# Attention stage: four matrix chunks a group at first, about two later, and evenly spaced matrix blocks

## The edit

The first 52 chunks go with groups 0 to 12, four to a group; the other 144 go with groups 13 to 80 (before: 7 for every 3 groups up to group 83). The blocks of the dense matrix (10 to 13) take their turns at groups 18, 45, 63 and 81 (before 27, 45, 63 and 88), and blocks 0 to 9 move to fit. A block's parts spread over up to 8 groups instead of 6. VectorE copies a finished tile's sums in the group in which its last chunk is multiplied, after that group's window is added and before the next one-hots are placed; before, it did so at the start of a later group.

```diff
-TURNS = ((0, 12), (1, 21), (10, 27), (2, 33), (3, 39), (11, 45), (4, 51), (5, 57), (12, 63), (6, 69), (7, 75), (8, 84),
-         (13, 88), (9, GA))
+TURNS = ((0, 12), (10, 18), (1, 24), (2, 30), (3, 39), (11, 45), (4, 51), (5, 57), (12, 63), (6, 69), (7, 75), (13, 81), (8, 87),
+         (9, GA))
+CHUNKS_BY = ((0, 0), (13, 52), (81, NC))
...
-                room = min(6, TURNS[n + 1][1] - at)
+                room = min(8, TURNS[n + 1][1] - at)
                 first = at + 2
-                room = room if TURNS[n + 1][1] - at >= 6 else 4 if n + 2 < len(TURNS) else 3
+                room = min(room, 4) if n == NB - 2 else room
                 out += [(n, j) for j in range(NB) if first + j * room // NB == q]
...
             for q in range(GA):
-                if q % 3 == 0 and 0 < q <= 3 * MT:
-                    tile_sums(dve, q // 3 - 1)
                 add(q)
+                for n in chunks_at(q):
+                    if n % CHUNKS == CHUNKS - 1:
+                        tile_sums(dve, n // CHUNKS)
                 if q + 2 < GA:
                     place(q + 2)
...
         def chunks_at(q):
-            return range(7 * q // 3, 7 * (q + 1) // 3) if q < 3 * MT else range(0)
+            def issued(q):
+                for (g, n), (g1, n1) in zip(CHUNKS_BY, CHUNKS_BY[1:]):
+                    if q <= g1:
+                        return n + (n1 - n) * (q - g) // (g1 - g)
+                return NC
+
+            return range(issued(q), issued(q + 1))
```

More of the change, by code:

```diff
@@ L65 @@
 ROW_TOP = 32768.0
-TURNS = ((0, 12), (1, 21), (10, 27), (2, 33), (3, 39), (11, 45), (4, 51), (5, 57), (12, 63), (6, 69), (7, 75), (8, 84),
-         (13, 88), (9, GA))
+TURNS = ((0, 12), (10, 18), (1, 24), (2, 30), (3, 39), (11, 45), (4, 51), (5, 57), (12, 63), (6, 69), (7, 75), (13, 81), (8, 87),
+         (9, GA))
+CHUNKS_BY = ((0, 0), (13, 52), (81, NC))
 KEPT_BACK = 11
-assert MT0 + MT == NT and RAWS * P == MT * BT and 3 * MT == 84
+assert MT0 + MT == NT and RAWS * P == MT * BT
 W_CONV1, W_MLP1, W_MLP2, W_CONV2, W_L1X, W_L1E, W_L1Z, W_L2, W_L3 = 0, 1, 2, 4, 5, 6, 7, 8, 9
```

## The program it belongs to

```python
def _L2_gnn_ref(feat, attention, src, dst, weight, h_bias):   # the attention layer
    h = feat @ weight + h_bias
    m = h[src] * attention
    return jax.ops.segment_sum(m, dst, num_segments=feat.shape[0])
...
for _ in range(K):                                             # the hop layer, K = 3
    h = jax.ops.segment_sum(norm[:, None] * h[src], dst, num_segments=n)
return h @ W + b
...
x = _layernorm(x + _L2_gnn_ref(x, edge_weight1, src, dst, ...), axis=-1)
x = _layernorm(x + _L3_gnn_ref(x, edge_index, L3_gnn_W, L3_gnn_b), axis=-1)
```

## Where the time went without the edit

| | |
|---|---|
| time, median of 3 runs | 7111.65 us (7102.81 to 7114.36) |
| the profiled execution's own time | 7118.79 us |
| its span | 7117.0 us |
| TensorE matmul busy | 5764.6 us (81%) |
| VectorE busy | 3542.4 us (50%) |
| GpSimd busy | 3162.5 us (44%) |
| gathers of the attention stage (L1581), x1209 | 1142.3 us |

### One profiled run, no edit

One profiled execution on the slowest core, in us unless ns is written; L12 is line 12 of the kernel. 1 busy time (PEld: TensorE's weight loads), 2 busy tenths in 40 slices (PEclk: granted clock), 3 DMA queues, 4 the chain that ended last, 5 costly groups with the idle time before them and its releaser, 6 DMA issues. The chain is left out here.

```text
span 7117.0 us, 172259 instructions
## 1 busy us (share of the span) xinstructions
PE 5764.6 (81%) x71345; PEld 4942.9 (69%) x71345; DVE 3542.4 (50%) x5217; ACT 2072.7 (29%) x3367; POOL 3162.5 (44%) x3136
## 2 busy tenths in 40 slices
PE   7999999995577777777775645788888877999999
PEld 6999979994234343333334635778878877999999
DVE  7999962112366666666656873444444443111111
ACT  4777750000245454545545740000000000000000
POOL 2111101004777777777776727766666670000000
PEclk9999999997788888888888977888999989999999
DMA  4444428884466666666657835777777866998998
GB/s 141 181 184 184 184 109 282 277 275 134 123 196 194 196 196 194 194 198 194 196 185 220 244 93 159 225 220 239 247 252 250 262 181 191 293 292 282 296 298 270
DMA packets 816852, 1517.98 MB, mean 213 GB/s; under 512 B 188594, under 2 KB 605624, under 8 KB 803480
## 3 DMA queue, kind: packets, MB, share of 16 engines
q1 hardware_dynamic: 475840, 1155.32, 48.9%
q10 hardware_dynamic: 244952, 252.40, 11.2%
q0 software_dynamic: 95520, 102.15, 6.2%
HBM read 1072.85 MB, written 436.67 MB: 212 GB/s over the span
## 5 line engine op out<-in xcount | busy, mean ns | idle before, releaser
L460 POOL DMA_INDIRECT gath<-tab_l,idx x1664 | 1570.2, 944 | 1003.9 <-issue 977.4
L1581 POOL DMA_INDIRECT gath<-tab_l,idx x1209 | 1142.3, 945 | 510.5 <-issue 360.7
L951 ACT CAST wide<-banks 128x784 uint16<-128x784 f32 x784 | 651.4, 858 | 227.3 <-PE banks L901 227.1
L915 PE MATMUL banks<-feat,wide 128*128 128x129 f16 x9604 | 670.8, 220 | 0.3 <-ACT wide L951 0.3
L2022 PE MATMUL banks<-wide 128*128 128x392 f16 x896 | 310.6, 377 | 442.3 <-DVE wide L2430 395.4
L1744 ACT CAST resid<-banks 128x392 f16<-128x392 f32 x896 | 419.1, 486 | 687.2 <-PE banks L2022 681.7
L915 PEld LDWEIGHTS banks<-feat,wide 128*128 128x128 fp8e4 x9604 | 606.5, 97 | 0.6 <-issue 0.5
L668 ACT ACTIVATE area<-area 128x448 f32<-128x448 f32 x56 | 32.3, 576 | 1885.9 <-DVE area L664 1854.8
L987 PE MATMUL banks<-wide,gath 128*128 128x128 f16 x9604 | 556.2, 220 | 5.0 <-DVE wide L761 2.6
L987 PE MATMUL banks<-wide,oneh 128*128 128x128 f16 x9604 | 552.3, 219 | 0.0
L987 PEld LDWEIGHTS banks<-wide,gath 128*128 128x128 fp8e4 x9604 | 543.5, 98 | 7.0 <-issue 3.7
(11 more groups left out here) (357 smaller groups left out, 10022.9 us busy)
## 6 DMA issues: line engine op xcount, KB each, us to landing
gath<-counts SPq DMA_DIRECT2D x294, 784.0 KB, 4.5
oneh<-counts SPq DMA_DIRECT2D x294, 784.0 KB, 4.6
matrix<-resid SPq DMA_DIRECT2D x224, 784.0 KB
feat<-matrix SPq DMA_DIRECT2D x196, 896.0 KB
counts<-wide SPq DMA_DIRECT2D x98, 1568.0 KB, 5.2
gath<-counts ACTq DMA_DIRECT2D x98, 784.0 KB
area<-counts ACTq DMA_DIRECT2D x98, 784.0 KB
area<-edge_feat SPq DMA_DIRECT2D x128, 448.0 KB
```

Of the source, the lines that this page charges most:

```text
L460: pool.indirect_dma_start(out=to[:, h, c, 0:H], out_offset=None, in_=table[:, :], in_offset=bass.IndirectOffsetOnAxis(ap=idx[:, slot, c:c ...
L915: last = T.matmul(bank[4 + u][:, 0:2 * H + 1], slab[u].bitcast(f8)[:, s * P:(s + 1) * P], rows1[:, s, 0:2 * H + 1], start=(s == 0), stop=( ...
L951: S.copy(to.rearrange("p s (b d) -> p b s d", d=2), banks[:, 2 * (g % 2):2 * (g % 2) + 2, :].rearrange("p b (h n) -> p (b h) n", h=2) [:, ...
L1581: pool.indirect_dma_start(out=near[:, h, c, 0:H], out_offset=None, in_=tab_l2[:, :], in_offset=bass.IndirectOffsetOnAxis(ap=idx[:, slot, c ...
```

## Expected

GpSimd's gathers or TensorE set the attention stage's pace, with 149.9 us of GpSimd waits as ceiling. Third chunks win 110 us, less 10 us for early groups and 10 us for tile copies: net 90 us, 7022 us, range 6980 to 7070.

## On the chip

Faster: a run takes 0.8% less time than it did.

| | before | after |
|---|---|---|
| median | 7112.38 us (4 runs, 7102.81 to 7114.36) | 7055.41 us (4 runs, 7045.56 to 7059.32) |
| ratio after to before | | 0.992, 95% interval 0.9903 to 0.9938 |
| span of the profiled execution | 7117.0 us | 7057.4 us |
| matmul busy, whole kernel | 5764.6 us | 5773.2 us |

The kernel became 57 us faster; 90 us was forecast. To find a gain of 0.8% that is spread over 93 groups, the stage is cut at the same groups in both traces. The next table does that with the start of the near product (L1156 before, L1157 after) of groups 0, 13, 26, 42, 82 and 92; the starts are 4260.9, 4470.3, 4694.9, 5015.9, 5727.4 and 5911.2 us before, and 4259.7, 4472.2, 4704.4, 4976.2, 5692.0 and 5858.1 us after.

A forecast was written before the change was run, and what follows sets the result against it.

The forecast's parts named there:

- The early groups have room for four chunks: Groups 0 to 12: four chunks take about 17 us of TensorE in a 16.2 us group, perhaps 10 us lost.
- A third chunk taken away saves 6.9 us: Three-part groups from 13 on: third chunks fall from 24 to 8, each saving 6.9 us on TensorE, 110 us.
- The 149.9 us in which GpSimd waits for TensorE: Attention stage: GpSimd's waits for TensorE to free a buffer, 149.9 us, are all a better matrix order can win.
- The tile copies: VectorE, between window and one-hots: parts may wait, 10 us; at worst 28 copies expose one-hots, 146 us, 7168 us; slower 0.06.

## Review

### Why the kernel became faster, and by less than forecast

A chunk is here an 896 KB load of the dense matrix with its 28 matmuls, a part a 784 KB load of edge counts with its 49; a group has one near product, on gathered rows, and two, three or four chunks and up to five parts go with it.

**The main cause: chunks went from groups that were full to groups in which TensorE waited for gathers.** In the first 13 groups TensorE had waited 78.8 us for gathers; with 52 chunks in place of 30 it waited 1.6 us, and the groups took 212.5 us instead of 209.4. The granted clock over them rose from 0.74 to 0.84, and their near products took 45.5 us instead of 61.2. That was paid back in groups 13 to 41, with 7 third chunks fewer: 504.0 us instead of 545.6. With the chunk schedule (and the new place of the tile copies) alone and every turn as before, the kernel was 33 us faster (ratio 0.9954, 0.994 to 0.9968), and its groups 13 to 41 took 500.9 us. With all the new turns, but 49 chunks in the first 18 groups and then 7 for every 3 groups, nothing was left of the gain (ratio 0.9994, 0.9979 to 1.0009).

**The second cause: the later end of the turns.** With block 13 at group 81 and block 8 at 87 instead of 8 at 84 and 13 at 88, groups 82 to 91 took 166.1 us instead of 183.7. The end of the stage on GpSimd and TensorE, the last gather and the last near product, before and after:

```profile
5885.94 0.94 POOL L1581 DMA_INDIRECT gath<-tab_l,idx  x1 [0.30 <-issue]
5911.18 3.05 PE L1156 MATMUL banks<-oneh,gath 128*64 128x128 f32 x26
```

```profile
5853.80 0.94 POOL L1589 DMA_INDIRECT gath<-tab_l,idx  x1 [0.30 <-issue]
5858.11 3.05 PE L1157 MATMUL banks<-oneh,gath 128*64 128x128 f32 x26
```

Before, groups 83 to 85 had no part and TensorE waited 25.0 us for gathers in groups 82 to 91; then 24 parts stood in groups 86 to 91, and the last near product began 24.3 us after the last gather had ended on GpSimd. After, 25 parts spread over groups 83 to 91, TensorE waited 7.5 us, and the 24.3 us became 3.4. So this is the main cause once more, with parts in place of chunks. With the chunk schedule and the late turns, but the early turns as before, groups 82 to 91 took 168.5 us, the 24.3 us became 6.7, and the kernel was at 0.9928 (0.9907 to 0.995), the same as with the whole change; with the old late turns it was at 0.9954, the 24.3 us were 25.7, and groups 82 to 91 took 188.4 us. The early turns and the spread over 8 groups moved time from one stretch to another and won nothing that could be measured.

The forecast's steps, one by one:

- *The early groups have room for four chunks, at a loss of about 10 us.* Right in kind; the loss was 3.1 us. The near products of these groups ran 15.7 us shorter in all (45.5 for 61.2), which was not in the sum.
- *A third chunk taken away saves 6.9 us, its wait of 3.70 us and its run of 3.17 us, and 16 go, so 110 us.* This is the step that failed: the term of 110 us was mis-sized. The 15 that left groups 13 to 81 brought 37 us there, and the last one left the end of the stage. The 7 from groups 13 to 41 brought 41.6 us, 5.9 each, near the forecast; but groups with three parts took 27.0 us there with a third chunk (9, before) and 23.2 without (6, after), only 3.8 apart, and where the rest of the 5.9 came from is not shown. The 8 from groups 42 to 81 brought nothing in this pair of profiles (715.8 us after, 711.5 before; 706.4 in the second profile after). Two things make that up. First, the 3.70 us was taken from one group of 29.90 us, while the 13 groups like it from 42 to 80 took 24.9 us on average; without the third chunk they took 22.6 us, so only 2.3 us went. The third part then waited 5.1 us instead of 2.8 for its load, and ran 5.2 us instead of 3.3, mostly at the lower clock, which gave back 4.2 us. Second, the third chunks that were left had moved from beside three parts to beside two, where each lengthens a group by 7.0 us (11.8 to 18.9). Put back beside three parts, six of the eight moved by one to three groups, the kernel took 7041.85 us where the changed one took 7054.18.
- *That the wait is one for bytes* was not in the forecast, which treated each wait as removable by itself. The load of a third part is issued behind those of two chunks, and the DMA engines were full (a share of 1.02, 329 GB/s) while TensorE waited 5.01 us. With half of each chunk loaded the third part waited 3.4 us on average instead of 5.1 and ran 4.4 us instead of 5.2, and groups 42 to 81 took 668.8 us instead of 715.8.
- *The 149.9 us in which GpSimd waits for TensorE are all that can be won.* They were no ceiling, as they end with the last gather. That wait fell by only 29 us (to 120.8), while TensorE's own waits for parts grew from 83.5 to 118.2 us. The last gather ended 32 us earlier (5886.88 to 5854.74), but the last near product began 53 us earlier (5911.18 to 5858.11): the other 21 us were won behind the last gather.
- *The tile copies, now between adding a window and placing one-hots, cost about 10 us, and at the worst push the one-hots onto TensorE's path for 146 us.* Neither is seen. Of the 41.3 us that TensorE waited for one-hots, 41.27 came ahead of the first group, and before it was 41.2. The waits of the chunks for anything but their load are 6.1 us in all (88.3 less 82.2). The copy was not moved by itself.
- *The end of the stage* was not in the sum, apart from its one third chunk; it gave 17.6 us, a fifth of what was forecast in all.

So the range (6980 to 7070 us) was kept partly by luck: the 17.6 us of the end, which the forecast did not work out, made good a part of what the third chunks did not bring. With the chunk schedule alone the ratio of 0.9954 would make about 7080 us of the 7112.38 before.

What stays open: why a third chunk beside three parts cost more in groups 13 to 41 (3.8 us) than in groups 42 to 80 (2.3 us). And groups 42 to 81 took 695.0 us with the chunk schedule alone and 702.6 us with the late turns added, with the same chunks and nearly the same turns in that stretch as the changed kernel, which took 715.8 us in one profile and 706.4 us in another. The kernel before has one profile only. Differences of 10 us in a stretch of one profile are therefore not to be explained one by one.

### What to carry to other kernels

When several streams of loads share the DMA engines, a wait that is taken away at one load can come back in large part at the next one: here 3.2 us for a chunk and 2.8 us for a part became 5.1 us for the part. Price a wait by two groups that differ in it alone, averaged over all such groups in the trace, and not by the wait shown in one row. Look, too, at what runs after the last gather, which no wait of GpSimd shows. And moving work into idle time pays by the groups it leaves: see to it that what is left behind stands where the engine would have waited anyway.

### What was not expected of the hardware

After a wait of 5.01 us TensorE's granted clock was 0.50 for the whole next part, 49 matmuls in 5.41 us; after a wait of 3.36 us in the kernel before it stayed at 1.00, and they took 2.91 us. So a wait that was 1.65 us longer came with a run that was 2.50 us longer. In groups 42 to 80 this was the common case: before, 10 of the 13 third parts ran at 1.00, after waits of 2.1 to 3.4 us; after the change none of the 12 beside two chunks did, after waits of 4.2 to 5.9 us. But a short wait does not promise the full clock: one third part before had 0.62 after 2.12 us. In the group shown the DMA engines reached 329 GB/s at a share of 1.02 while TensorE waited, and fell to 72 GB/s while it ran at the lower clock: there the two alternate instead of overlapping.
